# A decoder layer on one core: the output projection's piece moved ahead of the product of probabilities and values in TensorE's attention step

## The chip, the core and the metric

The kernel runs on one core of a Trainium2 chip. The core has five engines that run side by side and meet only at semaphores: TensorE (PE in the profile: matrix products, its weight loads shown as PEld), VectorE (DVE), ScalarE (ACT), GpSimd (POOL) and SyncE (SP), which here issues the DMA transfers. The metric is the device time of one execution in microseconds (us); lower is better.

## The reference

The layer has four batches of 512 tokens of width 512. It adds three blocks to its input one after the other:

```
x = x + attention(layernorm(x))          # 16 heads of 128, one shared K and one shared V
x = x + scan_block(ctx, layernorm(x))    # selective scan: 16 states per channel, 512 channels
x = x + mixture(layernorm(x))            # 32 experts of 256, and a shared expert of 1024
```

The change lies in the first of them:

```
Q = (x @ Wq).reshape(b, s, 16, 128);  K = x @ Wk;  V = x @ Wv
attn = softmax(einsum('bshd,btd->bhst', Q, K) * SCALE)
out = einsum('bhst,btd->bshd', attn, V).reshape(b, s, 16*128) @ Wo
```

## The kernel before

The program runs in five stages: preparation (projections of K and V, split weights, inputs of the scan), attention together with the scan (`attention_and_scan`), gate and shared expert, routed experts, and their output. Only the second is touched. Its attention is what TensorE is busy with, and its scan is what POOL and much of DVE and ACT are busy with; neither needs the other's results there.

Attention is an order written out by hand. A turn (`Turn`, `turns`) is four heads of one batch, so a batch of 16 heads has four turns and the stage 16 (turn 0 apart, turns 1 to 14 in a loop, turn 15 apart, and a tail that only drains). A turn has `STEPS` = 16 steps, four for each head; a step takes 128 of the 512 query rows. Every engine has its own list for a step, and works on things of different age. On TensorE (`body(u)`, L784) step i issues, by these short names:

- S, `scores(u, slot, i)` (L731): three products of 128x512 into `sps`, for the query rows of step i. Numbers are kept as a high and a low part, hence three products: lines 35, 36 and 37 of `split_matmul`.
- T, `transpose(u, i - 5)` (L741): four transposes of probabilities into `tps`, all but the last steps of the stage
- P, `project(u, ..., j, k)` (L720): a quarter of the queries' projection of a later head into `qps`, again three products
- V, `values(u, i - 6)` (L755): one fp32 product of 128x512, two records in the trace, into the bank `ops`; four of them, in four steps, add up a head's output
- O, `output(u, i)` (L768): one head's share of the output projection for 128 rows, three products into the one bank `ups`; two heads, so two steps, share a sum. It runs for the turn before, and is absent in turn 0 but for its last step.

The steps of a head are named 0, 1, 2, 3 by i modulo 4. What other engines do for these steps:

- every step: DVE takes the row maxima of `sps` (`row_max`, L889), then ACT the exponentials (`exps`, L828), then ACT copies out `tps` (`pt_out`, L839) and scales the rows of the step before (`normalise`, L834). For the scan ACT computes a decay (L853) and DVE a scan and a product (L913, L918).
- step 2: four V's are through, so ACT copies `ops` to `o_s` as the high part (`o_high`, L844), and DVE computes the low part after its `row_max` (`o_low`, L897). The next head's first V, in the same step 2, waits for that by the semaphore `o_lo`.
- step 3: a projection is through, so ACT copies `qps` to `q_s` (`q_high`, L821) ahead of its other work, and DVE computes the low part ahead of its `row_max` (`q_low`, L884). P of the same step waits for it.
- odd steps, 1 and 3: the sum in `ups` was finished by O of the even step before. DVE adds it to the residual `xa` right after `row_max` (`add_out`, L908), and O of the same odd step begins a new sum in the same bank, so it waits for that by the semaphore `acc` (L777).

All engines work in the order of their lists. SP's list holds the loads of the stage; among them are the next batch's inputs of the scan (`load_dt`), which stand behind a load of output weights (`load_wo`) that waits for the last O of a pair (`out_ps`).

Of the kernel before, what the change touches and what calls it, by code (L numbers as in the profile page):

```python
# [32 lines left out]
def split_matmul(pe, out, lhs_hi, lhs_lo, rhs_hi, rhs_lo, start, stop):  # L33

    pe.matmul(out, lhs_hi, rhs_hi, start=start, stop=False)  # L35
    pe.matmul(out, lhs_hi, rhs_lo, start=False, stop=False)  # L36
    return pe.matmul(out, lhs_lo, rhs_hi, start=False, stop=stop)  # L37
# [492 lines left out]
def attention_and_scan(nc, dm, g, x, scr):  # L530
# [25 lines left out]
    OUT0 = STEPS - 1  # L556
    with ExitStack() as ctx:
# [156 lines left out]
        def turns(eng, body):  # L714

            body(Turn(0, 0, 0, 0, first=True))
            with eng.Fori(1, TURNS - 1) as it:
                body(Turn(it, eng.snap(it * GH), eng.snap(it * GROUPS), eng.snap(it * STEPS)))
            body(Turn(TURNS - 1, (TURNS - 1) * GH, (TURNS - 1) * GROUPS, (TURNS - 1) * STEPS, final=True))
            body(Turn(TURNS, TURNS * GH, TURNS * GROUPS, TURNS * STEPS, tail=True))  # L720

        @block.tensor
        def _(pe):
            pe.sem_inc(s_ps, 8)
            pe.sem_inc(t_ps, 8)
            pe.sem_inc(pv, 2)
            pe.sem_inc(out_ps, GROUPS)

            def project(u, slot, j, k):

                if k == 0:  # L731
                    pe.wait_ge(wq_in[j % GH], (u.it + j // GH) * 16 + 16)
                    pe.wait_ge(q_lo, u.g4 + (j + 1))
                last = split_matmul(pe, qps[:], wq_s[:, j % GH, HI, k], wq_s[:, j % GH, LO, k], xk_s[:, slot, k],
                                    xk_s[:, slot, 4 + k], k == 0, k == KT - 1)
                if k == KT - 1:
                    last.then_inc(q_ps, 1)

            def scores(u, slot, i):
                j, s = divmod(i, ST)  # L740
                if s == 0:  # L741
                    pe.wait_ge(q_lo, u.g4 + (j + 2))
                pe.wait_ge(p_exp, u.g16 + (i + 1))
                c = slice(s * P, s * P + P)
                split_matmul(pe, sps[s % 2][:], q_s[:, j % 2, HI, c], q_s[:, j % 2, LO, c], xk_s[:, slot, XK_KHI],
                             xk_s[:, slot, XK_KLO], True, True).then_inc(s_ps, 1)

            def transpose(u, i):

                j, t = i // ST, i % ST  # L750
                if t == 0:
                    pe.wait_ge(p_nrm, u.g16 + (i + ST))
                pe.wait_ge(pt_sb, u.g16 + (i + 1))
                for s in range(ST):
                    last = pe.transpose(tps[:, s * P:s * P + P], p_s[:, j % 2, s, t * P:t * P + P], ident[:])  # L755
                last.then_inc(t_ps, 1)

            def values(u, i):
                j, t = i // ST, i % ST
                if j % GH == 0:  # L760
                    pe.wait_ge(v_in[t], (u.it + j // GH) // TPB * 16 + 16)
                if t == 0:
                    pe.wait_ge(o_lo, u.g4 + (j + 1))
                pe.wait_ge(pt_sb, u.g16 + (i + 2))
                pe.matmul(ops[:], v_s[:, t * P:t * P + P], pt_s[:, t % 2], start=t == 0, stop=t == ST - 1)\  # L765
                    .then_inc(pv, 1)

            def output(u, i):  # L768

                n = (i - OUT0) % STEPS  # L770
                back = 0 if i == OUT0 else GROUPS
                pair, s, h = n // (2 * ST), n // 2 % ST, n // (2 * ST) * PH + n % 2
                if n % (2 * ST) == 0:
                    pe.wait_ge(o_lo, u.g4 + (1 + PH if pair == 0 else 1))
                    pe.wait_ge(wo_in[pair], u.it * 16 + (16 if pair == 0 else 0))
                if n % 2 == 0:
                    pe.wait_ge(acc, u.g8 + (pair * ST + s - back + 1))  # L777
                c = slice(s * P, s * P + P)
                last = split_matmul(pe, ups[:], o_s[:, h, HI, c], o_s[:, h, LO, c], wo_s[:, h, HI], wo_s[:, h, LO],
                                    n % 2 == 0, n % 2 == 1)  # L780
                if n % 2 == 1:
                    last.then_inc(out_ps, 1)

            def body(u):  # L784
                if u.first:
                    for k in range(KT):
                        pe.wait_ge(xt_in[k], 16)
                        project(u, 0, 0, k)
                    pe.wait_ge(xk_in, 16)
                    project(u, 0, 1, 0)  # L790
                if not u.tail:
                    slot = u.it // TPB % 2
                    slot = slot if u.first or u.final else pe.snap(slot)
                    after = (u.it + 1) // TPB % 2
                    after = after if u.first or u.final else pe.snap(after)
                for i in range(STEPS):
                    if u.has(i):
                        scores(u, slot, i)
                    if u.has(i - T_LAG):
                        transpose(u, i - T_LAG)  # L800
                    j, k = divmod(i + Q_LEAD, KT)
                    if u.has(j * ST) and not u.tail:
                        if j == GH and k == 0:
                            pe.wait_ge(xk_in, (u.it + 1) // TPB * 16 + 16)
                        project(u, after if j >= GH else slot, j, k)
                    if u.has(i - V_LAG):
                        values(u, i - V_LAG)
                    if (i == OUT0 and not u.tail) or (i != OUT0 and not u.first):
                        output(u, i)

            turns(pe, body)

        @block.scalar
# [974 lines left out]
```

## Time and profile before

| | |
|---|---|
| median of 3 runs | 2303.39 us (2299.72 to 2303.78) |
| the profiled execution | 2305.01 us, span 2303.3 us |
| TensorE | 2075.5 us busy, 90% of the span |
| VectorE | 1558.9 us, 68% |
| ScalarE | 1273.2 us, 55% |
| GpSimd | 1158.7 us, 50% |
| mean granted TensorE clock | 0.947 of full speed |

The span runs from the first to the last instruction of the trace. Busy shares are means over five stages; the attention stage lies at about 280 to 1205 us. A matmul's recorded end is modelled and reaches past the start of the next, so lengths of TensorE's work are best read from start to start. A record's last bracket is the idle time of its engine ahead of it and what ended that.

### The profile page before, as it was taken

The page shows a single profiled execution, that of the slowest core. Times are in us where ns is not written, and L with a number is a line of the kernel's source. Part 1 is how long each engine was busy: PE and PEld are TensorE (multiplying, and loading weights), DVE is VectorE, ACT ScalarE, POOL GpSimd, SP SyncE. Part 2 cuts the span into 40 slices and gives each one's busy share as a digit, 9 for nine tenths or more (in the row PEclk, how much of TensorE's full clock was granted, in tenths as well). Part 3 has the DMA queues.
Part 4 walks back from the last instruction along what each step waited for, and adds up shares of the span by engine and source line. Part 5 has one row for each costly group of instructions (what it writes and reads, how often), then busy time and mean ns, then how long its engine had stood idle before and what let it go on. Part 6 is the DMA issues. An engine that isn't in the chain of part 4 may idle for free. (4 is left out here: it accounts for less than half of the span.)

```text
span 2303.3 us, 31839 instructions
## 1 busy us (share of the span) xinstructions
PE 2075.5 (90%) x9028; PEld 1550.8 (67%) x9028; DVE 1558.9 (68%) x2670; ACT 1273.2 (55%) x2368; POOL 1158.7 (50%) x893
## 2 busy tenths in 40 slices
PE   5755389999999999999985999899999999999998
PEld 3322166666666666666654777778888878888886
DVE  4887498888888888888866555155555555555554
ACT  3443288778787787787854333244444444444442
POOL 1544387757776777677730333334444434444441
PEclk8766599999999999999996999999999999999999
DMA  8664553345335533533225221132233322332223
GB/s 273 233 242 179 217 218 128 116 165 189 135 111 174 185 128 109 176 139 109 83 73 203 93 92 41 36 116 84 85 89 91 91 74 90 91 91 91 88 84 147
DMA packets 135864, 296.99 MB, mean 129 GB/s; under 512 B 12352, under 2 KB 67648, under 8 KB 131344
## 3 DMA queue, kind: packets, MB, share of 16 engines
q1 hardware_dynamic: 135824, 296.52, 37.8%
q8 instruction: 17, 0.28, 0.0%
q14 instruction: 23, 0.19, 0.0%
HBM read 234.09 MB, written 62.39 MB: 129 GB/s over the span
## 5 line engine op out<-in xcount | busy, mean ns | idle before, releaser
L1632 POOL TENSOR_TENSOR rc<-rt,cwb 128x512 f32<-128x512 f32 x256 | 332.8, 1300 | 467.0 <-ACT rt L1610 464.3
L964 POOL TENSOR_TENSOR mam_s<-mam_s,hb 128x512 f32<-128x512 f32 x256 | 328.8, 1284 | 221.7 <-DVE hb L918 160.7
L1645 DVE TENSOR_TENSOR hf<-rc,rt 128x512 f32<-128x512 f32 x256 | 179.1, 700 | 264.7 <-POOL rc L1632 264.7
L956 POOL TENSOR_TENSOR hb<-mam_s,bcs 128x512 f32<-128x512 f32 x256 | 327.7, 1280 | 60.6 <-DMA mam_s<-s_mam 60.4
L913 DVE TENSOR_TENSOR_SCAN hps<-hps,hb 128x512 f32<-128x512 f32 x256 | 310.8, 1214 | 11.3 <-POOL hb L956 10.8
L1610 ACT ACTIVATE rt<-z 128x512 f32<-128x512 f32 x256 | 152.8, 597 | 296.3 <-PE z L37 249.7
L765 PE MATMUL ops<-pt_s,v_s 128*128 128x512 f32 x512 | 270.5, 610 | 16.1 <-DVE o_s L897 15.8
L889 DVE TENSOR_REDUCE nmax<-sps 128x1 f32<-128x512 f32 x256 | 177.0, 691 | 106.7 <-PE sps L37 101.9
L828 ACT ACTIVATE p_s<-sps,nmax 128x512 f32<-128x512 f32 x256 | 175.8, 687 | 124.9 <-DVE nmax L889 123.3
L1592 ACT CAST h_s<-hf 128x512 fp32r<-128x512 f32 x256 | 159.2, 622 | 111.1 <-DVE hf L1645 107.4
L853 ACT ACTIVATE hps<-mam_s,a_neg 128x512 f32<-128x512 f32 x256 | 177.3, 693 | 67.6 <-DVE hb L918 43.6
L1649 DVE TENSOR_TENSOR h_s<-hf,h_s 128x512 fp32r<-128x512 f32 x256 | 179.1, 700 | 45.1 <-ACT h_s L1592 45.1
L35 PE MATMUL y<-h_s,w_s 128*128 128x512 f32 x512 | 205.2, 401 | 2.5 <-DVE h_s L1649 2.5
L35 PE MATMUL z<-xl,w_s 128*128 128x512 f32 x512 | 201.5, 394 | 5.8 <-DVE w_s L1660 5.8
L35 PE MATMUL ups<-wo_s,o_s 128*128 128x512 f32 x256 | 200.3, 782 | 3.5 <-DVE xa L908 3.4
L37 PE MATMUL z<-xl,w_s 128*128 128x512 f32 x512 | 201.6, 394 | 0.0
L36 PE MATMUL z<-xl,w_s 128*128 128x512 f32 x512 | 201.2, 393 | 0.0
L37 PE MATMUL y<-h_s,w_s 128*128 128x512 f32 x512 | 199.9, 390 | 0.0
L36 PE MATMUL y<-h_s,w_s 128*128 128x512 f32 x512 | 199.5, 390 | 0.0
L834 ACT ACTIVATE p_s<-p_s,rinv 128x512 f32<-128x512 f32 x256 | 187.6, 733 | 0.6 <-DVE rinv L893 0.6
L918 DVE TENSOR_TENSOR hb<-hps,bcs 128x512 f32<-128x512 f32 x256 | 172.8, 675 | 0.0
L35 PE MATMUL qps<-xk_s,wq_s 128*128 (+1 forms) x256 | 124.8, 487 | 41.5 <-DMA xk_s<-s_xk 32.5
(244 smaller groups left out, 4519.9 us busy)
## 6 DMA issues: line engine op xcount, KB each, us to landing
wq_s<-s_wq SPq DMA_DIRECT2D x64, 512.0 KB, 3.3
bcs<-s_bc SPq DMA_DIRECT2D x64, 512.0 KB, 3.6
wo_s<-s_wo SPq DMA_DIRECT2D x32, 1024.0 KB, 5.7
w_nat<-in_L_ffn_w SPq DMA_DIRECT2D x128, 256.0 KB, 4.6
cwb<-s_cw SPq DMA_DIRECT2D x64, 512.0 KB, 4.4
s_wo<-wo_sp SPq DMA_DIRECT2D x4, 2048.0 KB, 7.4
s_xk<-xk SPq DMA_DIRECT2D x4, 2048.0 KB, 7.6
s_mam<-mam SPq DMA_DIRECT2D x16, 512.0 KB, 3.3
```

The source lines that it names most:

```text
L35: pe.matmul(out, lhs_hi, rhs_hi, start=start, stop=False)
L36: pe.matmul(out, lhs_hi, rhs_lo, start=False, stop=False)
L37: return pe.matmul(out, lhs_lo, rhs_hi, start=False, stop=stop)
L765: pe.matmul(ops[:], v_s[:, t * P:t * P + P], pt_s[:, t % 2], start=t == 0, stop=t == ST - 1)\
L834: act.activation(p, p, ACT.Copy, scale=rinv[:, i % STEPS:i % STEPS + 1]).then_inc(p_nrm, 1)
L853: act.activation(hps[k % HP][:], mam_s[:, DT, k % KT], ACT.Exp, scale=g.a_neg[:, n, k % KT:k % KT + 1]).then_inc(m_da, 1)
L913: dve.tensor_tensor_scan(hps[k % HP][:], hps[k % HP][:], hb[:, k % HB], 0.0, ALU.mult, ALU.add)\
L956: pool.tensor_tensor(hb[:, k % HB], mam_s[:, DTU, k % KT], bcs[:, n, 0], ALU.mult).then_inc(m_dbu, 1)
L964: pool.tensor_tensor(y, y, hb[:, k % HB], ALU.add).then_inc(m_add, 1)
L1632: pool.tensor_tensor(rc[:, n % 2], rt[:, n % 2], cwb[:, q, c * T:c * T + T], ALU.mult).then_inc(c_ok, 1)
L1645: dve.tensor_tensor(hf[:, n], rc[:, n % 2], rt[:, n % 2], ALU.mult).then_inc(h_ok, 1)
L1649: dve.tensor_tensor(h_s[:, n, LO], hf[:, n], h_s[:, n, HI].bitcast(F32), ALU.subtract).then_inc(hl_ok, 1)
```

## The change

In TensorE's step, O is issued ahead of V and no longer behind it. Nothing is added or removed, and the lists of all other engines stay as they are.

```diff
@@ -803,10 +803,10 @@
                         if j == GH and k == 0:
                             pe.wait_ge(xk_in, (u.it + 1) // TPB * 16 + 16)
                         project(u, after if j >= GH else slot, j, k)
+                    if (i == OUT0 and not u.tail) or (i != OUT0 and not u.first):
+                        output(u, i)
                     if u.has(i - V_LAG):
                         values(u, i - V_LAG)
-                    if (i == OUT0 and not u.tail) or (i != OUT0 and not u.first):
-                        output(u, i)
```

TensorE's list in an odd step of the loop; qps is P, ops V, ups O and sps the next step's S, and the `L777 ISA` row computes the count that O waits for:

```order
 L36 MATMUL qps<-xk_s,wq_s 128x512
 L37 MATMUL qps<-xk_s,wq_s 128x512
-L765 MATMUL ops<-pt_s,v_s 128x512
 L777 ISA
 L35 MATMUL ups<-wo_s,o_s 128x512
 L36 MATMUL ups<-wo_s,o_s 128x512
 L37 MATMUL ups<-wo_s,o_s 128x512
+L765 MATMUL ops<-pt_s,v_s 128x512
 L743 REGISTER_ALU
 L35 MATMUL sps<-xk_s,q_s 128x512
```

O, with its wait for the addition, now follows P directly, and V stands between O and the next scores.

TensorE's list in an even step of the loop, where O waits for nothing on DVE; in the step 2 it is V that waits:

```order
 L36 MATMUL qps<-xk_s,wq_s 128x512
 L37 MATMUL qps<-xk_s,wq_s 128x512
-L765 MATMUL ops<-pt_s,v_s 128x512
-L35 MATMUL ups<-wo_s,o_s 128x512
-L36 MATMUL ups<-wo_s,o_s 128x512
-L37 MATMUL ups<-wo_s,o_s 128x512
+L35 MATMUL ups<-wo_s,o_s 128x512
+L36 MATMUL ups<-wo_s,o_s 128x512
+L37 MATMUL ups<-wo_s,o_s 128x512
+L765 MATMUL ops<-pt_s,v_s 128x512
 L743 REGISTER_ALU
 L35 MATMUL sps<-xk_s,q_s 128x512
```

V now has three more products ahead of it in its step, and the O that finishes a sum ends one V earlier.

## Rows read from the trace of the kernel before

**Rows 1.** Busy time by engine in two stretches of attention, then clock and DMA.

```profile
core 0: us, PE busy (x) PEld busy (x) DVE busy (x) ACT busy (x) POOL busy (x), PEclk, DMA share, GB/s
600.00:700.00 100.00, 98.30 (x431) 69.71 (x430) 88.14 (x144) 79.69 (x157) 72.16 (x58) 1.00 0.32 115
700.00:800.00 100.00, 96.13 (x411) 67.50 (x410) 84.69 (x138) 76.87 (x153) 68.69 (x55) 0.98 0.55 195
```

**Rows 2.** Waits, 300 to 1250 us: total us, times, longest.

```profile
PE ops L765 <- DVE o_s L897: 15.8, 62, 0.9
PEld ups L35 <- DVE xa L908: 33.7, 121, 1.2
```

**Rows 3.** Timeline (start, length, work): S's last product in steps 1, 2, 3, 0, 1.

```profile
701.57 0.39 PE L37 MATMUL sps<-xk_s,q_s 128*128 x1
...
704.96 0.39 PE L37 MATMUL sps<-xk_s,q_s 128*128 x1
...
708.85 0.39 PE L37 MATMUL sps<-xk_s,q_s 128*128 x1
...
712.24 0.39 PE L37 MATMUL sps<-xk_s,q_s 128*128 x1
...
715.62 0.39 PE L37 MATMUL sps<-xk_s,q_s 128*128 x1
```

**Rows 4.** Timeline, the step 1: maxima, addition, V, and O's second and third product.

```profile
702.00 0.69 DVE L889 TENSOR_REDUCE nmax<-sps 128x1 f32<-128x512 f32 x1 [0.91 <-PE sps L37]
...
702.61 0.68 DVE L908 TENSOR_TENSOR xa<-ups,xa 128x512 f32 x1
...
702.94 1.02 PE L765 MATMUL ops<-pt_s,v_s 128*128 128x512 f32 x2
...
704.03 0.40 PE L36 MATMUL ups<-wo_s,o_s 128*128 128x512 f32 x1
...
704.26 0.39 PE L37 MATMUL ups<-wo_s,o_s 128*128 128x512 f32 x1
```

**Rows 5.** Timeline, a step 3 near the end, without P: addition and O's second product.

```profile
1167.35 0.68 DVE L908 TENSOR_TENSOR xa<-ups,xa 128x512 f32<-128x512 f32 x1
...
1168.42 0.39 PE L36 MATMUL ups<-wo_s,o_s 128*128 128x512 f32 x1
```

**Rows 6.** Timeline, ACT and DVE in the step 2 and the start of 3.

```profile
704.49 0.58 ACT L844 CAST o_s<-ops 128x512 fp32r<-128x512 f32 x1
...
705.21 0.69 ACT L853 ACTIVATE hps<-mam_s,a_neg 128x512 f32<-128x512 f32 x1
705.38 0.69 DVE L889 TENSOR_REDUCE nmax<-sps 128x1 f32<-128x512 f32 x1 [0.31 <-PE sps L37]
...
705.99 0.68 DVE L897 TENSOR_TENSOR o_s<-ops,o_s 128x512 fp32r<-128x512 f32 x1
...
706.11 0.69 ACT L828 ACTIVATE p_s<-sps,nmax 128x512 f32<-128x512 f32 x1 [0.21 <-DVE nmax L889]
...
707.88 0.60 ACT L821 ACTIVATE q_s<-qps 128x512 fp32r<-128x512 f32 x1
...
708.51 0.69 DVE L884 SCALAR_TENSOR_TENSOR q_s<-qps,q_s 128x512 fp32r<-128x512 f32 x1
...
709.28 0.69 DVE L889 TENSOR_REDUCE nmax<-sps 128x1 f32<-128x512 f32 x1
```

**Rows 7.** Timeline, a step 3 of turn 0, which has no O ahead of it.

```profile
313.40 0.69 DVE L884 SCALAR_TENSOR_TENSOR q_s<-qps,q_s 128x512 fp32r<-128x512 f32 x1
...
314.01 0.68 DVE L889 TENSOR_REDUCE nmax<-sps 128x1 f32<-128x512 f32 x1
```

**Rows 8.** Timeline where a batch begins; the step 1 runs between the PE rows.

```profile
494.01 0.37 SPq L601 DMA_DIRECT2D wo_s<-s_wo  x1
...
501.04 0.39 PE L37 MATMUL sps<-xk_s,q_s 128*128 x1
501.06 1.27 POOL L956 TENSOR_TENSOR hb<-mam_s,bcs 128x512 f32<-128x512 f32 x1 [13.18 <-DMA mam_s<-s_mam]
...
508.56 0.39 PE L37 MATMUL sps<-xk_s,q_s 128*128 x1
```

## The prediction

> **What bounds the kernel now.** I read first the busy shares in stretches of the stage that the change touches. From 600 to 700 us TensorE is busy 98.30 of 100 us at a granted clock of 1.00, DVE 88.14, ACT 79.69 [rows 1]. TensorE sets the pace, and whatever it waits for is time, but DVE has only an eighth to spare, so its position inside a step counts. The list of waits says where TensorE is held: 62 times V (the product with the values) waits for `o_low` on DVE, 15.8 us in all; and 121 times the weight load of O's first product (the output projection) stood until `add_out` was through, 33.7 us [rows 2]. The first looks small and the second looks hidden. Both have to be read from the steps' lengths.
>
> S's last product starts at 701.57, 704.96, 708.85, 712.24, 715.62 [rows 3]: the steps last 3.39, 3.89, 3.39 and 3.38 us. So the wait of V in step 2 costs 0.51 us (the 15.8 us show only half of it), and a head takes 14.05 us. All times below are counted from the start of S's last product in their step, called zero.
>
> Inside a step [rows 4]: V starts at 702.94, that is at 1.37, which is also where P ends. O's products follow each other at 0.23 us (704.03, 704.26), so O is 0.69 long and its first one really begins at 704.03 - 0.23 = 703.80, or 2.23; V fills 0.86 before it. 1.37 + 0.86 + 0.69 + 0.46 for the next step's first two S products is 3.38, as measured. DVE: maxima at 0.43, addition to the residual at 1.04.
>
> **The price of a release.** When does a product start that truly waits for DVE? In a step of the last turn O had nothing ahead of it [rows 5]: the addition starts at 1167.35, O's first product at 1168.42 - 0.23 = 1168.19, so 0.84 after it. V in step 2 gives the same: `o_low` at 705.99 [rows 6], V 0.51 behind its due 706.33, at 706.84. I use 0.84 for both.
>
> **V in step 2: the wait that goes.** `o_low` starts at 1.03, so V may start at 1.87. Before, it was due at 1.37. Now O stands ahead and it is due at 1.37 + 0.69 = 2.06. The wait is gone with 0.19 to spare: -0.51 per head.
>
> **O in odd steps: the wait that comes.** The addition starts at 1.04, so O may start at 1.88. Before, V covered it to 2.23. Now O is due at 1.37. In step 1 TensorE stands 0.51 us; step 1 becomes 3.89. The addition reads the bank `ups` that O writes, and that step's S, T and P are all that is left to cover it.
> The Trainium skill, Perfetto Trace Analysis, Matmuls, asks that independent groups of matmuls rotate through different PSUM banks, so that one's evacuation overlaps the next one's products. Here all sums share one bank and V was the overlap; by that rule a change that takes the overlap away pays in every odd step, and rival 2 below falls; by the rows alone rival 2 keeps a small chance, 0.06 instead of 0.
>
> **Step 3: what becomes late next.** With the wait of step 2 gone, step 3 begins 0.51 us earlier, but DVE isn't ready for it. ACT's chain from the maxima of step 2 is closed: maxima 705.38, exponentials 706.11, copy and scaling, `q_high` 707.88, then `q_low` on DVE 708.51 [rows 6]. `q_low` is ahead of step 3's maxima in DVE's list. Back to back they are 0.61 apart, as 313.40 to 314.01 shows in turn 0, where step 3 also came early [rows 7]. Counted from step 2's zero (704.96): `q_low` 3.55, maxima 4.16, addition 4.77, O 4.77 + 0.84 = 5.61. Before, the maxima stood at 4.32 (709.28) and simply followed S. From O to the next zero there are O, V and two S products, 0.69 + 0.86 + 0.46 = 2.01, so steps 2 and 3 together take 7.62 us. Before they took 7.28; with no stall in either they would take 6.76. P of step 3 waits for `q_low` too, but ends ahead of 5.61 and costs nothing of its own.
>
> **Sum of a head.** Step 0 3.38, step 1 3.89, steps 2 and 3 7.62: 14.89 against 14.05, +0.84 us. O runs in turns 1 to 15, four heads each, 60 heads: +50.4 us.
>
> **Where a batch begins** (three times). Step 1 there takes 508.56 - 501.04 = 7.52 us, because POOL gets the next batch's inputs only at 501.06 after 13.18 us idle [rows 8]. Their loads stand on SP behind the load of output weights issued at 494.01, which waits for the O of the last step 2. That O now ends 0.86 + 0.51 = 1.37 us earlier in its step, and the steps 2 and 3 that follow last 0.34 longer, so the data come 1.71 us earlier against TensorE's work: -1.7 each if the transfers keep their length, nothing if they don't. I take -1.7. Also the addition is not late in such a step, TensorE being held elsewhere, so 0.51 drops out: together -2.2 times 3 = -6.6.
> **The end.** In the last turn and the tail steps lack P, and V was full cover for O's wait in 3 or so; I add 1 us (0 to 3).
> **Other parts.** Step 0 has no wait on DVE for O. `o_high` in step 2 now comes after a V that ends at the step's edge: in the changed step 1 V ends 0.46 ahead of the next zero, ACT can start some 0.2 later, and needs 0.58 and the decay's 0.69 (704.49, 705.21), so the exponentials could start at about 1.05. They start at 1.15 now, with 0.21 of ACT's idle time ahead [rows 6]. It fits, by 0.1 us. If it didn't, everything from `q_high` on would slip: up to 0.3 per head, +18 us, is my upper bound for this.
>
> Total: +50.4 - 6.6 + 1 = +44.8. On the profiled execution's 2305.0 that is 2349.8; this execution is 1.6 above the median of the runs, so I forecast 2349 for the median, slower by 2%.
>
> **Rivals.**
> 1. *DVE's chain in step 3 doesn't bind* (say `q_high` finds ACT free earlier): then both odd steps lose 0.51, a head +0.51, 60 heads +30.6, less 6.6 and plus 1: +25, 2328. For it: only one step, in turn 0, is shown with the pitch of 0.61. Against: the rows of ACT from 706.11 on leave no gap but work.
> 2. *The release is earlier than I price it, so that the cover is not needed* and only V's gain is left: -0.51 times 60 = -30.6, and the transfers at three batch starts give 5 more: 2268. The point from which it decides is an addition that reaches TensorE at 1.37, where I have 1.88; the kernel gets faster once both odd stalls together stay under 0.51. For it: 121 waits were so short in the list (0.28 us each). Against: the last turn [rows 5], where the same pair is seen with nothing between and takes 0.84.
> 3. *The stalls swap evenly*, 2303: needs exactly half of what I have in both odd steps, or V and O free to pass one another, for which no row speaks.
> 4. *The granted clock falls.* It stayed at 1.00 from 600 to 700 us with a stall of 0.51 in each head; now a head has 0.51 and 0.86. A tenth of the stage at 1.2 instead of 2.4 GHz would double 3.38 us in some 24 steps, +81: 2430. The 0.98 of 700 to 800 us, which holds a batch start with its longer stall, speaks a little for it.
> By a rule of the Trainium skill (TensorE: Matmul & The Clock Gate, A second HAM failure mode) frequent micro-idles between groups of products that cycle through PSUM queues make the clock swing; the stretch with a stall in each head stayed at 1.00, so the trace doesn't agree so far.
>
> **How the numbers follow.** Forecast with its own spread (2335 to 2368: the bounds of batch starts, end and `o_high`) 0.67, rival 1 0.18, rival 2 0.06, rival 3 0.04, rival 4 0.05. The range 2326 to 2368 takes in the forecast and rival 1. About 0.2% (5 us) is what a measurement of this kernel tells from no change: faster 0.06, within it 0.03 (most of rival 3), slower 0.91.
>
> **What the profile after would show.** Waits: V on `o_low` almost gone, from 62 to a few; in its place some 117 waits of O's first product for `add_out`, on PE and not only on the weight loads. Steps of 3.38, 3.89, then 7.62 for steps 2 and 3. In step 3 maxima right behind `q_low`, at 4.16 after step 2's zero. TensorE's busy share in attention down from 98.30 by some 5 points, DVE's down too. Stages behind attention unchanged. Wrong would be: steps of 3.38 for the odd ones (rival 2), maxima of step 3 at 0.43 (rival 1), records 0.4 apart where they were 0.23 (rival 4).

## The result, and the profile after

The changed kernel takes 2351.72 us, median of 4 runs (2350.35 to 2354.29), against 2303.59 (2299.72 to 2306.07) for the kernel before: 1.0212 times as long, 95% interval 1.0194 to 1.0229. Forecast were 2349 us, range 2326 to 2368. It is slower, by 48 us.

Busy time by engine in the first stretch of [rows 1], now in the changed kernel:

```profile
core 0: us, PE busy (x) PEld busy (x) DVE busy (x) ACT busy (x) POOL busy (x), PEclk, DMA share, GB/s
600.00:700.00 100.00, 96.36 (x406) 65.55 (x404) 82.47 (x135) 75.63 (x149) 67.75 (x55) 1.00 0.35 126
```

TensorE's share fell from 98.30 to 96.36 only, although it gets 6% less done in the stretch (406 records for 431): the modelled ends of matmuls fill half of each stall. The clock stayed at 1.00 in this stretch.

The costly waits of TensorE in the changed kernel, 300 to 1300 us (total us, times, longest), and V's line from its page (its idle time is at the end of the row):

```profile
PEld ups L35 <- DVE xa L908: 82.0, 122, 1.5
PE ups L35 <- DVE xa L908: 29.7, 104, 1.5
...
L765 PE MATMUL ops<-pt_s,v_s 128*128 128x512 f32 x512 | 262.0, 593 | 1.1 <-DVE o_s L897 1.1
```

Against [rows 2]: V's wait for `o_low` went from 15.8 us to 1.1. O's first product, which the list of before showed held 5 times, is now held 104 times. Its 29.7 us are again about half of what the wait costs. The steps' lengths tell that, from S's last product in the steps 1, 2, 3, 0, 1 (timeline of the changed kernel, as in [rows 3]):

```profile
647.28 0.39 PE L37 MATMUL sps<-xk_s,q_s 128*128 x1
...
651.19 0.39 PE L37 MATMUL sps<-xk_s,q_s 128*128 x1
...
654.56 0.39 PE L37 MATMUL sps<-xk_s,q_s 128*128 x1
...
658.81 0.39 PE L37 MATMUL sps<-xk_s,q_s 128*128 x1
...
662.18 0.39 PE L37 MATMUL sps<-xk_s,q_s 128*128 x1
```

Step 1 takes 3.91 us (3.39 before), step 2 3.37 (3.89), step 3 4.25 (3.39), step 0 3.37 (3.38): a head 14.90 instead of 14.05. Step 1 from the inside, what answers to [rows 4]:

```profile
648.32 0.68 DVE L908 TENSOR_TENSOR xa<-ups,xa 128x512 f32 x1
...
649.05 0.19 PEld L35 LDWEIGHTS ups<-wo_s,o_s 128*128 128x128 f32 x1 [0.68 <-DVE xa L908]
...
649.39 0.39 PE L36 MATMUL ups<-wo_s,o_s 128*128 128x512 f32 x1
...
649.86 1.02 PE L765 MATMUL ops<-pt_s,v_s 128*128 128x512 f32 x2
```

The addition starts at 1.04 after the step's zero, as before; now O's weights load only when it is through, and O's first product starts at 649.39 - 0.23 = 649.16, 0.84 after the addition's start. V, the former cover, follows. Steps 2 and 3, what answers to [rows 6]:

```profile
651.61 0.69 DVE L889 TENSOR_REDUCE nmax<-sps 128x1 f32<-128x512 f32 x1 [0.84 <-PE sps L37]
...
652.22 0.68 DVE L897 TENSOR_TENSOR o_s<-ops,o_s 128x512 fp32r<-128x512 f32 x1
...
653.24 1.02 PE L765 MATMUL ops<-pt_s,v_s 128*128 128x512 f32 x2
...
654.11 0.60 ACT L821 ACTIVATE q_s<-qps 128x512 fp32r<-128x512 f32 x1
...
654.74 0.69 DVE L884 SCALAR_TENSOR_TENSOR q_s<-qps,q_s 128x512 fp32r<-128x512 f32 x1
...
655.34 0.68 DVE L889 TENSOR_REDUCE nmax<-sps 128x1 f32<-128x512 f32 x1
...
655.94 0.68 DVE L908 TENSOR_TENSOR xa<-ups,xa 128x512 f32 x1
...
656.67 0.19 PEld L35 LDWEIGHTS ups<-wo_s,o_s 128*128 128x128 f32 x1 [0.67 <-DVE xa L908]
...
657.01 0.39 PE L36 MATMUL ups<-wo_s,o_s 128*128 128x512 f32 x1
```

V starts at 653.24 with no wait. In step 3 P waits for `q_low`: its second product starts at 655.82, so P starts at 655.59, or 1.03 after its zero where it is due at 0.67. `q_low`, maxima and addition run back to back on DVE at 3.55, 4.15 and 4.75 after step 2's zero (651.19), and O starts at 656.78, or 5.59. So the 0.86 us by which step 3 is long are two waits in a row: over ten such steps P waits 0.41 us and O another 0.45.

Where a batch begins, step 1 takes 5.56, 5.51 and 8.47 us in the changed kernel, 7.52, 7.42 and 7.66 in the one before. The first and the third, what answers to [rows 8] (SP's issue of the scan's inputs, and POOL's first use of them; between the two starts, O's first product in the step 1 of the first):

```profile
503.26 4.36 SPq L615 DMA_DIRECT2D mam_s<-s_mam  x4
...
510.57 1.28 POOL L956 TENSOR_TENSOR hb<-mam_s,bcs 128x512 f32<-128x512 f32 x1 [13.00 <-DMA mam_s<-s_mam]
...
515.01 0.50 PE L35 MATMUL ups<-wo_s,o_s 128*128 128x512 f32 x1 [0.44 <-DVE xa L908]
...
983.13 4.37 SPq L615 DMA_DIRECT2D mam_s<-s_mam  x4
...
992.50 1.26 POOL L956 TENSOR_TENSOR hb<-mam_s,bcs 128x512 f32<-128x512 f32 x1 [15.05 <-DMA mam_s<-s_mam]
```

From issue to use it takes 7.31 and 9.37 us; in the kernel before it was 6.5 to 6.8 at all three.

The granted clock is not at 1.00 in all of these steps. Whole step 1, columns as in the first list of this section: the first batch start of the kernel before, the first and the third of the changed kernel, and the second and third of `odd_only`, an experiment below:

```profile
501.04:508.56 7.52, 5.24 (x16) 3.36 (x15) 4.79 (x7) 5.93 (x12) 7.50 (x7) 0.77 0.58 222
...
511.58:517.14 5.56, 3.87 (x17) 2.31 (x15) 4.79 (x7) 4.26 (x10) 5.56 (x6) 1.00 0.56 212
991.50:999.97 8.47, 5.21 (x17) 3.35 (x16) 4.79 (x7) 5.23 (x11) 7.47 (x7) 0.80 0.53 201
...
758.05:763.92 5.87, 3.84 (x16) 2.31 (x15) 4.79 (x7) 4.57 (x11) 5.87 (x6) 1.00 0.67 254
1001.24:1008.75 7.51, 5.48 (x16) 3.23 (x15) 4.79 (x7) 4.68 (x11) 7.51 (x7) 0.77 0.50 188
```

The kernel before has 0.77, 0.77 and 0.78 at its three starts, the changed one 1.00, 1.00 and 0.80. In the low part (504.9 to 506.7 of the first) products follow each other at 0.43 us instead of 0.23, the lower of the two levels, 1.2 for 2.4 GHz; TensorE had stood 2.28 us for its inputs just before. The two starts of `odd_only` show the price: POOL has its data 0.70 us ahead of zero in both, TensorE stands 1.57 us in both, and the one with the low clock is 1.64 us longer. Why the clock falls in one of them and not in the other, no row tells.

### The profile page after: what moved, and what is told of

Its sections match the earlier page's. It is cut to its first block and busy times, and to the rows that moved or that the text cites. A ratio compares the mean times of both kernels' runs of the same rounds, so it can differ in the third digit from the quotient of the medians.

```text
span 2352.6 us, 31839 instructions
## 1 busy us (share of the span) xinstructions
PE 2103.5 (89%) x9028; PEld 1546.6 (66%) x9028; DVE 1552.4 (66%) x2670; ACT 1272.7 (54%) x2368; POOL 1161.3 (49%) x893
## 5 line engine op out<-in xcount | busy, mean ns | idle before, releaser
L765 PE MATMUL ops<-pt_s,v_s 128*128 128x512 f32 x512 | 262.0, 593 | 1.1 <-DVE o_s L897 1.1
L35 PE MATMUL sps<-xk_s,q_s 128*128 (+1 forms) x256 | 201.3, 786 | 0.0
```

## The experiments

My theory: the time comes from when DVE's addition (`add_out`) starts, and in step 3 from DVE's queue that has become late. The rivals: that O ahead of V costs by itself; that V's removed wait is worth its whole 0.51 us; that ACT's chain and not DVE's list binds step 3. Ratios are against the kernel before, run in turns with each kernel. Step lengths are means over 13 heads of one profile each, in the order of steps 0, 1, 2, 3.

| kernel | steps, us | head | median, us | ratio (95%) |
|---|---|---|---|---|
| before | 3.38 3.38 3.89 3.38 | 14.03 | 2303.6 | |
| changed | 3.38 3.90 3.38 4.24 | 14.90 | 2351.7 | 1.0212 (1.0194 to 1.0229) |
| step2_only | 3.38 3.38 3.38 3.79 | 13.92 | 2297.4 | 0.9965 (0.9951 to 0.9979) |
| odd_only | 3.38 3.90 3.89 3.90 | 15.08 | 2367.1 | 1.0276 (1.0261 to 1.0292) |
| step1_only | 3.38 3.90 3.90 3.38 | 14.57 | 2334.2 | 1.0130 (1.0115 to 1.0146) |
| small_add | 3.38 3.40 3.38 3.79 | 13.95 | 2294.8 | 0.9961 (0.9945 to 0.9976) |
| after_early_q | 3.38 3.90 3.38 4.22 | 14.88 | 2351.5 | 1.0212 (1.0195 to 1.0229) |
| add_first | 3.38 3.39 3.39 3.78 | 13.94 | 2293.6 | 0.9960 (0.9950 to 0.9970) |
| step2_early_q | 3.39 3.38 3.39 3.39 | 13.55 | 2270.8 | 0.9860 (0.9843 to 0.9876) |

**The change in parts.** Three kernels put O ahead of V in some steps only:

```diff
+                    runs = (i == OUT0 and not u.tail) or (i != OUT0 and not u.first)
+                    if runs and i % ST in (2,):     # (1, 3) in odd_only, (1,) in step1_only
+                        output(u, i)
                     if u.has(i - V_LAG):
                         values(u, i - V_LAG)
-                    if (i == OUT0 and not u.tail) or (i != OUT0 and not u.first):
+                    if runs and i % ST not in (2,):
                         output(u, i)
```

> O goes ahead of V in step 2 of a head alone; steps 0, 1 and 3 keep the order of before. My theory: V's wait for o_low goes (step 2 from 3.89 to 3.38 us), but step 3 then begins ahead of DVE: q_low stays 3.55 after step 2's zero, P of step 3 starts 0.92 after it (in turn 0 of the kernel before: 313.40 to 314.32) at 4.47, so P, V, O and two S products end at 4.47 + 0.69 + 0.86 + 0.69 + 0.46 = 7.17 where they ended at 7.28. A head 13.93 instead of 14.05, 60 heads -7 us, the batch starts -1.3 each: 2303.6 - 11 = 2293. Rival, that only the wait of V counts and nothing on DVE becomes late: steps 2 and 3 take 6.76, -31 and -4: 2268. Rival, that the late addition of the changed kernel comes from any earlier step 3: about 2303.

Measured 2297.4. Step 2 fell to 3.38 as in both rivals, but step 3 rose to 3.79, the 7.17 - 3.38 of my theory. Its timeline (S's last products bound the steps 2 and 3, this step 3 being 3.73 long; between them `q_low` and the weight load of P's first product):

```profile
632.05 0.39 PE L37 MATMUL sps<-xk_s,q_s 128*128 x1
...
635.44 0.39 PE L37 MATMUL sps<-xk_s,q_s 128*128 x1
...
635.60 0.69 DVE L887 SCALAR_TENSOR_TENSOR q_s<-qps,q_s 128x512 fp32r<-128x512 f32 x1
...
636.35 0.19 PEld L35 LDWEIGHTS qps<-xk_s,wq_s 128*128 128x128 f32 x1 [0.32 <-DVE q_s L887]
...
639.17 0.39 PE L37 MATMUL sps<-xk_s,q_s 128*128 x1
```

P of step 3 now waits for `q_low`. So the gain of V's removed wait is 0.11 us a head and not 0.51. The total missed 2293 by 4 us, and the batch starts account for it: they lasted 7.59, 6.59 and 8.88 us and not 1.3 less than before.

> O goes ahead of V in the odd steps 1 and 3 alone. My theory: steps 1 and 3 each stand about 0.5 us for the addition (3.89 each), V's wait in step 2 stays (3.89), a head 15.05 instead of 14.05: 60 heads +60, batch starts and end together about -2: 2361. If the cost came from O standing ahead of V in even steps too, or from a general loss of overlap, it would be half of what the changed kernel shows, about 2327.

Measured 2367.1, with 3.90 in both odd steps, so a cost halved by leaving the even steps alone is out. Sixty heads of +1.05 are 63; I had worked with 1.00.

> O goes ahead of V in step 1 alone. My theory: step 1 3.89 instead of 3.38, all else as before: 57 times 0.51 = +29: 2333. Rival, that a delay in step 1 is taken back by the wait of V in step 2 (which then finds o_low done): 2303. At batch starts step 1 stays at about 7.5 us, since the O of step 2 ends where it did.

Measured 2334.2. Nothing is taken back in step 2 (3.90): its wait is counted from its own scores, which come later too. Batch starts stayed at 7.5 to 8.0. The parts nearly add by heads: step2_only's -0.11 and odd_only's +1.05 make +0.94, the whole change +0.87. By medians they don't (-6 and +64 against +48): 4 us of the difference are those heads, the rest lies at the batch starts and in the drain at the end, where odd_only takes 3.1 us more than the changed kernel.

**Is it the addition, or O's place?** `small_add` leaves out the addition for 480 of the 512 columns, so its result is not that of the layer; it only tells where the time is.

```diff
-                dve.tensor_tensor(xs, ups[:], xs, ALU.add).then_inc(acc, 1)
+                dve.tensor_tensor(xs[:, 0:32], ups[:, 0:32], xs[:, 0:32], ALU.add).then_inc(acc, 1)
```

> The changed kernel, with the addition to the residual done for 32 of 512 columns only (the rest of it is left out), so the same wait is released sooner by most of 0.6 us. My theory: step 1 back to 3.38 or 3.4; in step 3 the addition starts at 4.77 and releases O before P ends at 5.16, so steps 2 and 3 take 7.17: a head 13.93 to 14.0, in all about 2303.6 - 7 - 7 = 2290 (2286 to 2298). Rival, that O ahead of V costs by itself (weight loads, the change between kinds of products) and not by the wait: still about 2350.

Measured 2294.8 with TensorE's list exactly that of the changed kernel. Step 3 of small_add:

```profile
635.11 0.18 DVE L908 TENSOR_TENSOR xa<-ups,xa 128x32 f32 x1
...
635.35 0.19 PEld L35 LDWEIGHTS ups<-wo_s,o_s 128*128 128x128 f32 x1 [0.17 <-DVE xa L908]
635.46 0.40 PE L35 MATMUL ups<-wo_s,o_s 128*128 128x512 f32 x1
```

An addition of 0.18 instead of 0.68 us releases O just as P ends. O's place costs nothing by itself; its wait does. add_first does the same with all of the work left in. It exchanges two calls in DVE's list, so that the addition stands ahead of the maxima in odd steps:

```diff
+                    if not u.first and i % 2:
+                        add_out(u, i)
                     if not u.tail:
                         row_max(u, i)
-                    if not u.first and i % 2:
-                        add_out(u, i)
```

> The changed kernel with DVE's addition ahead of the row maxima in odd steps. My theory: what costs is only when the addition starts. In step 1 DVE is idle 0.9 us ahead of the maxima, so the addition fits there and step 1 is 3.38; in step 3 it starts at 4.16 instead of 4.77 and frees O at 5.00, ahead of P's end, so steps 2 and 3 take about 7.17 to 7.3: a head 13.93 to 14.05, in all about 2295 (2290 to 2303). Rival, that the later maxima in step 3 (by 0.6) delay ACT's chain and the next scores: steps 2 and 3 stay at 7.6, a head 14.4, 2322.

Measured 2293.6, head 13.94. In its timeline the addition of a step 1, then the addition and the maxima of a step 3:

```profile
628.79 0.68 DVE L908 TENSOR_TENSOR xa<-ups,xa 128x512 f32 x1
...
636.90 0.68 DVE L908 TENSOR_TENSOR xa<-ups,xa 128x512 f32 x1
...
637.50 0.68 DVE L889 TENSOR_REDUCE nmax<-sps 128x1 f32<-128x512 f32 x1
```

The first runs in DVE's idle time ahead of step 1's zero (629.36). The maxima of step 3 are 0.6 later than in the changed kernel, and the step after it is still 3.38: the rival is wrong, maxima are not on the path there. So the order of TensorE alone is 2% slower, and the same order with two calls on DVE exchanged is 0.4% faster than before. Its steps 3 of 3.78 keep P's wait for `q_low`, as in `step2_only`.

**Whose queue binds step 3?** The edit is the same in both kernels, on top of the changed one and of step2_only:

```diff
@@ ACT, step i
-                    if i in Q_OUT and not u.tail and u.has(Q_OUT[i] * ST):
-                        q_high(u, Q_OUT[i])
...
                     if u.has(i - T_LAG):
                         pt_out(u, i - T_LAG)
+                    if i + 1 in Q_OUT and not u.tail and u.has(Q_OUT[i + 1] * ST):
+                        q_high(u, Q_OUT[i + 1])
                     if not u.tail and u.has(i - 1):
                         normalise(u, i - 1)
@@ DVE, step i
-                    if i in Q_OUT and not u.tail and u.has(Q_OUT[i] * ST):
-                        q_low(u, Q_OUT[i])
...
                         scan(u, i)
-                        if u.has(i - 1):
-                            times_c(u, i - 1)
+                    if i + 1 in Q_OUT and not u.tail and u.has(Q_OUT[i + 1] * ST):
+                        q_low(u, Q_OUT[i + 1])
+                    if not u.tail and u.has(i - 1):
+                        times_c(u, i - 1)
```

> The changed kernel with q_high and q_low in step 2 as in step2_early_q. Two theories of why its step 3 takes 4.24 us: ACT's chain to q_high makes the maxima late (then moving q_high ahead of normalise frees them: step 3 3.9, a head 14.55, 21 us less: 2331), or DVE's own list does, since q_low, wherever it stands, and the scan's product still come ahead of the maxima (then the maxima of step 3 start at 4.14 where they started at 4.16, and the time stays at 2351). I hold the second.

Measured 2351.5. DVE in step 2 and 3 of after_early_q: `q_low`, the scan's product, maxima, addition, and what waits:

```profile
656.50 0.69 DVE L884 SCALAR_TENSOR_TENSOR q_s<-qps,q_s 128x512 fp32r<-128x512 f32 x1
...
657.11 0.68 DVE L918 TENSOR_TENSOR hb<-hps,bcs 128x512 f32<-128x512 f32 x1
...
657.70 0.68 DVE L889 TENSOR_REDUCE nmax<-sps 128x1 f32<-128x512 f32 x1
...
658.30 0.68 DVE L908 TENSOR_TENSOR xa<-ups,xa 128x512 f32 x1
...
659.04 0.50 PE L35 MATMUL ups<-wo_s,o_s 128*128 128x512 f32 x1 [0.57 <-DVE xa L908]
```

Step 2's zero is 653.55, so the maxima start at 4.15, where they did. P of step 3 no longer waits here (its second product at 657.84 is 0.23 behind 657.61, or 0.67 after step 3's zero of 656.94), and the step is as long as before: what counts there is O's release. The maxima are held by DVE's own list, which from the scan at 655.26 on has `q_low`, the product, maxima and addition in a row. At most 0.12 us of it is still ACT's: `q_low` starts 1.24 after the scan, the product in the changed kernel 1.12.

> O ahead of V in step 2 alone, and in step 2 ACT does q_high ahead of normalise, DVE q_low ahead of the scan's product (times_c), both of which stood at the start of step 3. My theory: with q_low at about 2.9 after step 2's zero instead of 3.55, P of step 3 (due at 4.05) waits no more, the addition starts at 4.75 and frees O at 5.59, just ahead of its due 5.61: every step 3.38, a head 13.52 instead of 14.05, 60 heads -32: about 2271 (2266 to 2280, by what the batch starts do). Rival, that the remaining 0.35 to 0.5 us of step 3 in step2_only was not the wait of P for q_low: no gain over step2_only, 2297.

Measured 2270.8. Its steps 2 and 3, with P's first product:

```profile
624.25 0.39 PE L37 MATMUL sps<-xk_s,q_s 128*128 x1
...
627.20 0.69 DVE L887 SCALAR_TENSOR_TENSOR q_s<-qps,q_s 128x512 fp32r<-128x512 f32 x1
...
627.63 0.39 PE L37 MATMUL sps<-xk_s,q_s 128*128 x1
...
628.22 0.48 PE L35 MATMUL qps<-xk_s,wq_s 128*128 x1
...
631.01 0.39 PE L37 MATMUL sps<-xk_s,q_s 128*128 x1
```

`q_low` stands ahead of P by 0.3 us, P waits no more, and all four steps take 3.38 or 3.39: TensorE's own work. Here the maxima and the addition are as late as in after_early_q, and with O behind V that costs nothing.

**The batch starts.** SP's list, two of the four loads of the scan's inputs moved ahead of the load of output weights:

```diff
                     if new and j == 0 and b:
-                        for k in range(KT):
+                        for k in range(2, KT):
                             sp.wait_ge(m_scan, it * PIECES - KT + k + 1)
                             load_dt(b, k)
...
+                    if j == 3 and it % TPB == TPB - 1 and b + 1 < B:
+                        for k in range(2):
+                            sp.wait_ge(m_scan, (it + 1) * PIECES - KT + k + 1)
+                            load_dt(b + 1, k)
                     if j == 3 and it:
                         sp.wait_ge(out_ps, it * GROUPS + GROUPS)
                         load_wo(it, 1)
```

> The kernel before, with SP's first two loads of the next batch's scan inputs (load_dt of pieces 0 and 1) moved ahead of the load of output weights that waits for O. Theory for the stall of 4 us at each of three batch starts: these loads are issued late behind that wait and then share the DMA engines with 1.5 MB of weights. Moved, they land before step 0: the long step 1 falls from 7.5 to about 3.4 us, three times -4: 2292. Rival, that the stall comes from stores and loads of y or from the weights of the broadcasts: no change, 2303.

Measured 2292.5, ratio 0.9956 (0.9942 to 0.9970). Step 1 at all three batch starts takes 3.38, and the clock is 1.00 there: of the 4.1 us that each gains, some 1.6 is the clock that no longer falls. The first of them:

```profile
492.11 0.95 SPq L615 DMA_DIRECT2D mam_s<-s_mam  x2
...
497.38 1.29 POOL L960 TENSOR_TENSOR hb<-mam_s,bcs 128x512 f32<-128x512 f32 x1 [9.69 <-DMA mam_s<-s_mam]
...
500.84 0.39 PE L37 MATMUL sps<-xk_s,q_s 128*128 x1
...
504.22 0.39 PE L37 MATMUL sps<-xk_s,q_s 128*128 x1
```

> The changed kernel with the first two loads of the next batch's scan inputs ahead of the load of output weights. In the changed kernel step 1 at a batch start takes 5.56, 5.51 and 8.47 us. If all of it above the usual 3.9 is the late data, 1.7 + 1.6 + 4.6 = 7.9 goes: 2344. If the third (8.47) has another cause, only some 3.3 goes: 2348.

Measured 2344.1, ratio 1.0170 (1.0153 to 1.0187), with 3.90, 3.88 and 3.89 at the batch starts. So all of the third start's 8.47 came from the late data, the low clock that went with them (0.80) included.

> step2_early_q and before_dt_first together: O ahead of V in step 2 alone, q_high and q_low at the end of step 2, and the first two loads of the next batch's scan inputs ahead of the load of output weights. If the gains add, 2303.5 - 33 - 11 = 2260 (2256 to 2266). If the faster steps use up the time that the loads have, batch starts keep a part of their stall: 2266 or more.

Measured 2263.8 (2262.2 to 2264.1), ratio 0.9823 (0.9807 to 0.9839): 41 us faster than before. It is the fastest of all, and 2 us short of the sum of the two gains (33 and 11). The second sentence of the expectation looked at the wrong place, since the batch starts are 3.38, 3.36 and 3.36. In its profile two steps 2 (4.62 and 4.48 us) and a step 3 (3.95) in the turns that begin a batch are long. The first of them:

```profile
515.14 1.10 PE L769 MATMUL ops<-pt_s,v_s 128*128 128x512 f32 x2 [0.99 <-DMA v_s<-s_v]
```

V waits for the new batch's values: the next load on SP's list that has no slack left. The second long step 2 has the same wait (V at 733.38, 0.85 us idle for `v_s`). In the long step 3 it is the scan's next inputs: POOL starts at 717.22 after 1.32 us idle for `mam_s`, DVE's scan follows late, and with it the addition that O waits for. `before_dt_first` already had one such step, a step 2 of 5.68 us at the second start, where V stood 2.06 us for `v_s`.

## Why the prediction was right, and where it was off

- *The costs of steps.* A release of 0.84 us, step 1 at 3.89, steps 2 and 3 at 7.62, a head at +0.84: measured 0.84, 3.90, 7.62 and +0.87. This carried the result: 60 heads are 52 us, and with -4.6 at the batch starts and +0.8 at the end that makes the 47.8 us by which the stretch from the first zero of turn 1 to O's last product grew. That V's wait, 0.51 us, was one of step lengths and not of the list's 15.8 us was needed for it.
- *Step 3.* The chain `q_low`, maxima, addition came out at 3.55, 4.15, 4.75, O at 5.59, forecast 3.55, 4.16, 4.77, 5.61. What I called ACT's closed chain is at most half of the cause: after_early_q opened it and DVE's list held the maxima at the same place. In the kernel before the maxima of step 3 followed S, so its rows could not tell the two apart. P's wait, said to cost nothing of its own, does cost nothing on top in the changed kernel (without it, in after_early_q, the two steps still take 7.60), and is what is left in step2_only.
- *`o_high` after V.* It did fit: exponentials at 1.15 in step 2, as before.
- *Batch starts.* -6.6 us was forecast and -4.6 came, and that the two are near is luck, since the parts came out otherwise. Steps of 5.56, 5.51 and 8.47 for 7.52, 7.42 and 7.66 are -3.1, and the 60 heads hold 0.51 for each of these steps that is already in that: -1.5. Three things make the -3.1.
  - The data, forecast at -5.1, gave -1.2: counted from step 1's zero, POOL's first use went from 0.02, -0.09 and 0.20 to -1.01, -1.07 and 1.00. The loads were issued 1.37 us earlier in their step as said, but I let the transfers keep their length, and they took 7.3, 7.3 and 9.4 us for 6.6. Before, SP issued queries' weights, output weights and scan inputs 2.1 and 0.4 us apart; now the first two are 0.7 apart. In the three kernels with the 2.1, nine starts took 6.4 to 7.2 us from issue to use; in the six kernels with the 0.7 (those with O ahead of V in step 2), eighteen took 6.8 to 9.4. That the three loads then hold each other up is what this suggests; no run separates it, and why the third start is 2 us behind the first two, with the same spacing on SP, stays open.
  - The addition was said not to be late there. It was: at the first start O's first product stands for it (515.01). With the clock at 1.00, such a step takes 5.84 or 5.85 us plus the time of POOL's first use where V is ahead (step2_only's second start, step2_early_q's first two), and 6.57 or 6.58 where O is ahead (the changed kernel's first two, odd_only's second). That is 0.73 us a start, +2.2.
  - The granted clock, which I had left out of this term, gave the rest, -4.0. By the same count the low clock cost 1.6 to 1.7 us at each of the three starts before, 4.9 in all, and in the changed kernel 0.9 at the third start only.

  These lengths are of one execution each. Over the other kernels batch starts went from 5.1 to 9.3 us, and the profiled executions of step1_only and after_early_q lie 6 us or more above the others of the same kernel, so another execution of the changed kernel can well show other starts.
- *The end.* +1 forecast. From S's last product of the last turn's step 11 to the last product of O it is 40.72 us for 38.21, +2.5. The 60 heads hold 1.7 of that (step 3 of the third head and the whole fourth), so it is +0.8, within the 0 to 3 given.
- *The working.* The step of [rows 5] is one in which P is missing; V does stand ahead of O, from 1166.98 to 1167.84, and O starts 0.35 after it. The release of 0.84 holds, as O truly waited, but V was no full cover there. The sum gives 2303.4 + 44.8 = 2348, not 2349, and the bounds of the single terms give 2347 to 2373 (-1 and +2 for the end, +5 for transfers, +18 for `o_high`), so the 2335 and 2368 of the forecast's own spread don't follow from them.
- *What the profile would show.* Waits and steps came as written, and the clock did away from the batch starts. TensorE's busy share did not: I said 5 points down, it was 2, for the reason told above; the count of records in the stretch shows the 6%.
- *Rivals.* Rival 1 (2328) fell with the 4.24 of step 3, rival 2 (2268) with the 104 waits of O, rival 3 with both, rival 4 with the clock at 1.00 wherever no batch begins. The low clock it spoke of is real, but it sat in the batch starts, and in the kernel before more than in the changed one. It is also what made the 0.98 from 700 to 800 us in [rows 1]. The Trainium skill's rule that products should rotate through PSUM banks (Perfetto Trace Analysis, Matmuls) held here as a warning: with one bank, the evacuation that V had covered was exposed. add_first shows another way to keep the overlap, which is to evacuate earlier. A second bank for O's sums was not tried.

## What to carry to other kernels

An instruction that needs nothing new is the cover for one that waits. Before moving it, find the release of each wait that it covers, from zero of the step to the waiting engine's start, and compare it with the new due time; here 0.51 us saved in one step stood against 0.51 and 0.86 in two others. Read the price of a wait from the distance between like instructions in two steps, not from the list of waits. And when an engine is freed in one step, look at once at the next queue's own list: here the maxima had 0.16 us of slack and P 0.11, and the gain was 0.11 us a head until `q_high` and `q_low` moved too. Where TensorE stands for its data, read the granted clock of the step as well: it made 1.6 of the 4 us that a batch start cost before.

## What the runs showed that I had not expected

- A wait of TensorE was shown at half to a third of its cost: 15.8 us in the list against 62 times 0.51 = 32 us; in the changed kernel 29.7 for O against some 57 times 0.51 and 60 times 0.45 = 56 us, and 7.8 for P against 60 times 0.41 = 25 us, since products' recorded ends (0.39 us) reach past the next start (0.23 us). The list's row for the weight load is no better guide: 82.0 us in the changed kernel, and before 33.7 us where nothing was lost.
- Loads of the same size, issued 1.7 us earlier, were first used only 1.0 us earlier at the first batch start and 0.8 us later at the third, all counted from step 1's zero. A fixed time from issue to landing is no safe term for loads behind 1.5 MB of others.
- The low clock of a batch start (0.77 before) was worth 1.6 us a time, more than all that the earlier data brought.
